# Attention spikes by ScalarE's sign function instead of VectorE's compare

### What does this kernel compute?

```python
xn = layernorm(x)
Q, K, V = (spike(layer_norm(xn @ W.T + b) - 1) for W, b in the three)     # zeros and ones, 16 heads of 16
attn = 16 - hamming(Q, K) + log_pe_bias(N, N)                             # whole numbers
out = spike(einsum("bhlm,bhmd->bhld", attn * scale, V) - 0.5)             # the attention's spikes
s = spike(layer_norm(out @ Wo.T + bo) - 1)                                # the output spikes
ids = argmin(dist2(rms_norm(xn), centroids)); h = rms_norm(xn) @ up_w[ids]
a, g = split(h); ffn = (a * silu(g)) @ down_w[ids] + xn
return x + s * silu(ffn)
```

### Which lines change?

The attention's spikes move from DVE to ACT. ACT's Sign gives -1 or 1, not 0 or 1, so Wo is kept at half its size (-0.5 for -1.0) and the column sums of the halves, eight one-column products beside the fourth transposition, are added to the bias. Sign must never see a zero: DVE finds the smallest whole number that reaches the threshold and takes half from it (`step_n`), in some nine small steps ahead of the first spikes. The product that gives the threshold's constant moves ahead of `attend_near(1, 1)`. ACT's and DVE's programs are put in a new order around this.

```diff
@@ -191,6 +191,9 @@
         m_lo, _ = place("m_lo", [P, D], BF16, at=at_sq[1] + 2 * D)
         neg16, _ = place("neg16", [P, 2], BF16)
         thr2, _ = place("thr2", [P, 2], F32)
+        near3 = r8[:, 4, :].rearrange("p (a b) -> p a b", b=2)
+        below = r8[:, 5, 0:6].rearrange("p (a b) -> p a b", b=2)
+        step_n, _ = place("step_n", [P, 2, 2], F32)
 
 
         row_a, at_ra = zip(*[place(f"row_a{k}", [P, ROWA], F32, at=at_xn[2 * k] if k < 2 else None) for k in range(4)])
@@ -255,6 +258,8 @@
         cols_set, gain_inv = sem("cols_set"), sem("gain_inv")
         ny_kept, bias_n, pick_set = sem("ny_kept"), sem("bias_n"), sem("pick_set")
         sgn = small[:, 0:8]
+        half_sums, way, size, size_inv = small[:, 120:122], small[:, 122:123], small[:, 123:124], small[:, 124:125]
+        sums_kept, step_set = sem("sums_kept"), sem("step_set")
         tables_made = sem("tables_made")
         dve_n, pool_n = sem("dve_n"), sem("pool_n")
         group_n, aggr_done, norm_n, sq_done = sem("group_n"), sem("aggr_done"), sem("norm_n"), sem("sq_done")
@@ -411,7 +416,7 @@
 
             def output_bias():
 
-                pe.wait_ge(bias_n, 10)
+                pe.wait_ge(bias_n, 11)
                 pe.wait_ge(spiked, 3 * (NT - 2))
                 for n in range(DC):
                     for part in range(3):
@@ -431,6 +436,13 @@
 
                 for c in range(DC):
                     last = pe.transpose(xt_bank[:, c * P:(c + 1) * P], xn[k % 4][:, 1 + c * P:1 + (c + 1) * P], ident[:, :])
+                if k == 3:
+                    pe.wait_ge(w_split, 4)
+                    for n in range(DC):
+                        for c in range(DC):
+                            for m, w in enumerate((wo_hi, wo_lo)):
+                                last = pe.matmul(xt_bank[:, D + n:D + n + 1], w[:, c, n * P:(n + 1) * P].bitcast(F32),
+                                                 ones32[:, 0:1], start=(c == 0 and m == 0), stop=(c == 1 and m == 1))
                 last.then_inc(xt_done, 1)
 
             def project(k, i):
@@ -569,8 +581,7 @@
             pe.wait_ge(qt_kept, NT)
             pe.matmul(bank[7][:, 0:D], sum_rows, sc16[:, :], start=True, stop=True).then_inc(sv_done, 1)
 
-            for h in range(DC):
-                attend_near(1, h)
+            attend_near(1, 0)
             pe.wait_ge(m_done, 2)
             pe.wait_ge(neg_made, 1)
             for c in range(DC):
@@ -579,6 +590,7 @@
                 pe.matmul(bank[7][:, c:c + 1], m_lo[:, cs], ones16[:, 0:1], start=False, stop=False)
                 last = pe.matmul(bank[7][:, c:c + 1], sc16[:, cs], neg16[:, 0:1], start=False, stop=True)
             last.then_inc(cvec_done, 1)
+            attend_near(1, 1)
             pe.wait_ge(ld_b, 16)
             for c in range(2):
                 for h in range(DC):
@@ -727,7 +739,7 @@
                 act.wait_ge(w_turned, p + 1)
                 into = w_hi[:, :, p * D:(p + 1) * D] if p < 3 else wo_hi[:, :, :]
                 act.activation(into, source[:, :].rearrange("p (c n) -> p c n", c=DC), ACT.Copy,
-                               scale=1.0 if p < 3 else -1.0).then_inc(w_high, 1)
+                               scale=1.0 if p < 3 else -0.5).then_inc(w_high, 1)
 
             base(0)
             base(1)
@@ -793,9 +805,9 @@
             def ss_out(c, n):
                 return ss[:, bass.ds(c * CH + n, 1), 3:4].rearrange("p a b -> p (a b)")
 
-            def high_parts(e):
-
-                for half in range(DC):
+            def high_parts(e, halves=range(DC)):
+
+                for half in halves:
                     if e == E - 1:
                         act.wait_ge(at_done, DC * NCH // 2 * (half + 1))
                     act.activation(up_hi[:, e, half, :], up_raw[:, e, half, :], ACT.Copy,
@@ -807,12 +819,28 @@
             keep_output_bias()
             high_parts(1)
             act.wait_ge(sums_done, NT)
-            for c in range(NCH - 1):
-                squares_out(c % 2, c // 2)
-                if c == 3:
+
+            def attention_spikes(c):
+                s = c % 2
+                after(act, wo_done, 2 * (c - 1))
+                for h in range(DC):
+                    act.wait_ge(at_done, DC * c + h + 1)
+                    act.activation(a_sp[s][:, h, :], at_bank(c, h)[:, :], ACT.Sign, bias=step_n[:, 0, h:h + 1],
+                                   scale=way).then_inc(at_spiked, 1)
+
+            act.wait_ge(step_set, 1)
+            attention_spikes(0)
+            for c in range(1, NCH):
+                attention_spikes(c)
+                if c == NCH - 1:
+                    high_parts(E - 1, (1,))
+                squares_out((c - 1) % 2, (c - 1) // 2)
+                if c == 4:
                     act.wait_ge(pos_done, 2)
-                if c < NCH - 3:
-                    high_parts(c + 2)
+                if c < E - 2:
+                    high_parts(c + 1)
+                elif c == E - 2:
+                    high_parts(E - 1, (0,))
 
             def turned_high(k, i):
 
@@ -822,7 +850,6 @@
                 act.activation(e_xh[k % 2][:, :, :], bank[7][:, 0:D].rearrange("p (c n) -> p c n", c=DC),
                                ACT.Copy).then_inc(ext_high, 1)
 
-            high_parts(E - 1)
             turned_high(0, 0)
             squares_out((NCH - 1) % 2, NCH // 2 - 1)
 
@@ -898,7 +925,7 @@
             dve.wait_ge(vec_turned, 1)
             V.tensor_copy(vc[:, :], bank[4][:, 0:NV]).then_inc(vec_kept, 1)
             dve.wait_ge(vec_kept, 1)
-            gain = vc[:, G_:G_ + 8]
+            gain, scale = vc[:, G_:G_ + 8], vc[:, SCALE_:SCALE_ + 1]
             V.tensor_scalar(w_raw[:, 0:3, :, D:D + 1].rearrange("p a c n -> p (a c) n"), vc[:, B_:B_ + 6].unsqueeze(2),
                             -1.0, None, ALU.mult)
 
@@ -936,6 +963,8 @@
             def low_part(k, i):
                 t, s = k + RA * i, k % 2
                 dve.wait_ge(hi_done, t + 1)
+                if k == 3:
+                    V.tensor_copy(half_sums, xt_bank[:, D:D + DC]).then_inc(sums_kept, 1)
                 V.tensor_tensor(x_lo[s][:, :, :], xt_bank[:, 0:D].rearrange("p (c n) -> p c n", c=DC),
                                 x_hi[s][:, :, :].bitcast(F32), ALU.subtract).then_inc(lo_done, 1)
 
@@ -951,7 +980,7 @@
 
                 dve.wait_ge(w_high, p + 1 if p < 1 else p + 2)
                 hi, lo = (w[:, :, p * D:(p + 1) * D] if p < 3 else o[:, :, :] for w, o in ((w_hi, wo_hi), (w_lo, wo_lo)))
-                V.scalar_tensor_tensor(lo, source[:, :].rearrange("p (c n) -> p c n", c=DC), 1.0 if p < 3 else -1.0,
+                V.scalar_tensor_tensor(lo, source[:, :].rearrange("p (c n) -> p c n", c=DC), 1.0 if p < 3 else -0.5,
                                        hi.bitcast(F32), ALU.mult, ALU.subtract).then_inc(w_split, 1)
 
             centred(0)
@@ -1005,11 +1034,24 @@
                                            bm.unsqueeze(2).broadcast_to([P, 4, 2]), ALU.subtract)
                 elif part == 4:
                     made = V.tensor_tensor(bc, bc, sgn, ALU.mult)
-                elif part in (5, 7, 9):
-                    at = 4 * (part - 5)
+                elif part == 5:
+                    dve.wait_ge(sums_kept, 1)
+                    made = V.tensor_tensor(bc[:, 6:8], bc[:, 6:8], half_sums, ALU.add)
+                elif part in (6, 8, 10):
+                    at = 4 * (part - 6)
                     made = V.tensor_copy(b16[:, at:at + 8], bc)
+                elif part == 11:
+                    made = V.tensor_scalar(way, scale, 0.0, 2.0, ALU.is_ge, ALU.mult)
+                elif part == 12:
+                    made = V.tensor_scalar(way, way, -1.0, None, ALU.add)
+                elif part == 13:
+                    made = V.tensor_tensor(size, scale, way, ALU.mult)
+                elif part == 14:
+                    made = V.tensor_scalar(size_inv, size, 1e-30, None, ALU.max)
+                elif part == 15:
+                    made = V.reciprocal(size_inv, size_inv)
                 else:
-                    at = 4 * (part - 6)
+                    at = 4 * (part - 7)
                     made = V.tensor_tensor(bc, bc, b16[:, at:at + 8], ALU.subtract)
                 made.then_inc(bias_n, 1)
 
@@ -1056,7 +1098,7 @@
                 for part in range(2):
                     for t in STATS_AT.get(k, ()):
                         stats(t, part)
-                if 0 <= k - 9 < 10:
+                if 0 <= k - 9 < 16:
                     output_bias(k - 9)
                 if 0 <= k - 2 < NT:
                     dve.wait_ge(rs_done, k - 1)
@@ -1105,20 +1147,23 @@
             step(V.tensor_tensor(rt[:, 0, :], rt[:, 0, :], rms, ALU.mult))
             step(V.scalar_tensor_tensor(A, A, -2.0, over_t(ny[:, :]), ALU.mult, ALU.add))
 
-            def attention_spikes(c, halves=range(DC)):
-                s = c % 2
-                after(dve, wo_done, 2 * (c - 1))
-                for h in halves:
```

(34 more changed lines are left out.)

### What did one profiled run look like?

The page is one execution under the profiler, slowest core; times in us unless marked ns, Lnnn a source line. Parts: engine busy times, 40 slices in busy tenths (PEclk is TensorE's granted clock), DMA queues, the critical chain, the costliest instruction groups (busy, mean ns, idle before and its releaser), DMA issues.

```text
span 385.5 us, 9398 instructions
## 1 busy us (share of the span) xinstructions
PE 365.9 (95%) x2583; PEld 309.6 (80%) x2584; DVE 314.4 (82%) x785; ACT 224.9 (58%) x611; POOL 225.8 (59%) x296
## 2 busy tenths in 40 slices
PE   8999999999999999977699999999999999999992
PEld 4888888888877888865588888888888888888881
DVE  6789999998668999997477788887777777787884
ACT  4598788888743343451555555555555655555561
POOL 4677777787601225664456666666666666666643
PEclk9999999999999999999899999999999999999997
DMA  6686768463299121439122222223223222332000
GB/s 221 214 280 199 212 172 280 144 195 114 84 189 237 56 82 29 137 110 298 55 68 75 83 66 73 86 86 95 64 81 94 74 81 86 92 95 63 28 17 0
DMA packets 31874, 45.44 MB, mean 118 GB/s; under 512 B 4113, under 2 KB 25810, under 8 KB 31716
## 3 DMA queue, kind: packets, MB, share of 16 engines
q1 hardware_dynamic: 25200, 29.73, 26.8%
q0 software_dynamic: 6416, 15.26, 13.5%
q10 hardware_dynamic: 228, 0.10, 0.1%
HBM read 36.84 MB, written 15.63 MB: 136 GB/s over the span
## 4 chain that ended last, share of the span: by engine, by line
PE 66%; DVE 16%; DMA 6%; issue 5%; ACT 3%; SPq 1%; POOL 1%; ACTq 0%; DVEq 0%; POOLq 0%
PE bank L646 20%; PE bank L454 16%; PE bank L665 12%; DMA row_a<-rows_a,slot_id 4%; PE bank L629 3%; DVE up_lo L1209 3%; DMA down_sb<-in_down_w 2%; DVE s_out L1201 2%; PE bank L618 2%; DVE a_sp L1113 2%; PE bank L433 2%; ACT d_hi L848 2%; PE bank L519 2%; PE bank L386 1%; PE bank L364 1%
## 5 line engine op out<-in xcount | busy, mean ns | idle before, releaser
L1268 DVE TENSOR_TENSOR d_lo<-down_sb,d_hi 128x1024 fp32r<-128x1024 f32 x38 | 46.6, 1225 | 35.2 <-ACT d_hi L848 35.2
L848 ACT ACTIVATE d_hi<-down_sb 128x1024 fp32r x38 | 40.3, 1060 | 47.8 <-issue 22.6
L1416 POOL DMA_INDIRECT row_a<-rows_a,slot_id x39 | 40.5, 1037 | 45.1 <-DVE e_o L1282 25.4
L1450 POOL DMA_INDIRECT out_x<-e_o,slot_id x39 | 44.8, 1149 | 19.4 <-issue 14.4
L646 PE MATMUL bank<-up_hi,e_xh 128*128 x156 | 52.0, 415 | 0.0
L1422 POOL DMA_INDIRECT row_s<-rows_s,slot_id x39 | 39.5, 1013 | 19.4 <-issue 11.6
L646 PE MATMUL bank<-up_hi,e_xl 128*128 x156 | 48.5, 392 | 1.0 <-DVE e_xl L1220 1.0
L646 PE MATMUL bank<-up_lo,e_xh 128*128 x156 | 48.5, 392 | 0.0
L822 ACT ACTIVATE e_xh<-bank 128x256 fp32r<-128x256 f32 x39 | 15.0, 385 | 39.8 <-issue 16.0
L768 ACT ACTIVATE junk<-bank 128x256 bf16<-128x256 f32 x96 | 35.4, 379 | 4.6 <-PE bank L454 4.3
L646 PEld LDWEIGHTS bank<-up_hi,e_xl 128*128 128x128 f32 x156 | 29.2, 188 | 7.9 <-DVE e_xl L1220 1.5
(11 more groups left out here) (227 smaller groups left out, 985.3 us busy)
## 6 DMA issues: line engine op xcount, KB each, us to landing
up_raw<-in_up_w SPq DMA_DIRECT2D x16, 512.0 KB, 4.1
rows_a<-xn SPq DMA_DIRECT2D x32, 129.0 KB, 2.4
rows_a<-in_x SPq DMA_DIRECT2D x8, 512.0 KB, 13.0
down_sb<-in_down_w SPq DMA_DIRECT2D x8, 512.0 KB, 6.2
xs<-in_x SPq DMA_DIRECT2D x7, 512.0 KB, 4.0
rows_s<-s_out SPq DMA_DIRECT2D x8, 256.0 KB, 2.9
blk_tab<-in_blocks SPq DMA_DIRECT2D x1, 1024.0 KB, 5.2
row_a<-rows_a,slot_id POOLq DMA_INDIRECT x39
```

Of the source, the lines that this page charges most:

```text
L848: act.activation(d_hi[:, :, :], down_sb[:, bass.ds(e, 1), :, :].rearrange("p a c n -> p (a c) n"), ACT.Copy).then_inc(d_high, 1)
L1268: V.tensor_tensor(d_lo[:, :, :], down_sb[:, bass.ds(e, 1), :, :].rearrange("p a c n -> p (a c) n"), (d_hi if k < ST else d_end)[:, :, :].b ...
L1416: G.indirect_dma_start(row_a[s % 4][:, :], None, rows_a, bass.IndirectOffsetOnAxis(ap=slot_id[:, s:s + 1], axis=0), bounds_check=N - 1, oo ...
L1450: G.indirect_dma_start(out, bass.IndirectOffsetOnAxis(ap=slot_id[:, s:s + 1], axis=0), e_o[s % 4][:, :], None, bounds_check=N - 1, oob_is_ ...
```

### What were the times without the change?

| | before |
|---|---|
| time, median of 3 runs | 384.81 us (384.73 to 385.58) |
| profiled execution: its time, its span | 387.33 us, 385.5 us |
| PE, DVE, ACT busy over the span | 95%, 82%, 58% |
| 122 to 176 us: DVE busy | 52.2 of 54 us |
| the same stretch: ACT busy | 23.1 of 54 us |
| PE idle most: 182 to 188 us | 2.02 us busy of 6 |
| DVE pass of the attention spikes, 128x512 (L1113) | 802 ns |
| ACT pass over 128x512 out of PSUM (L863) | 686 ns |
| PE load of 128x128 fp32 weights (L646) | 188 ns |

### Did it help?

Change in run time: -1.1%.

The changed kernel took 381.64 us (median of 4 runs, 381.43 to 381.93) where the kernel before took 385.19 us; the ratio is 0.9894, with a 95% interval of 0.9865 to 0.9924. A repeat beside the experiments gave 0.9909 (0.9880 to 0.9937). It is faster by about 1%, some 3.5 to 4 us.

What follows compares the result with a forecast made beforehand. From 122 to 176 us nearly gapless DVE was taken to bound the kernel, its output spikes delaying SyncE's down-weight loads. 4.4 - 0.5 - 0.7 = 3.2 us gained, giving 381.6 us, between 379.6 and 383.6; faster with 0.86.

Steps and rivals of the forecast that it cites:

- the wait that it named: SyncE, in order: four loads of down weights wait for DVE's output spikes (171.7 us), though PE finished the bank at 166.2 us.
- 4.4 us gained: Output spikes of group 5 at 167.3 us, so SyncE's loads issue near 167.7 instead of 172.1 us.
- 1.2 us of added work: Ahead of and in the projections: 0.5 us for the later first output projection, 0.7 us for products and DVE steps.
- The projections' share: In the projections, PE above 90% busy: eight one-column fp32 products and six more small DVE steps may cost 0.7 us.
- The other term, 0.5 us: Before the first spikes: nine small DVE steps, constant one near product earlier; first output projection from 117.0 to about 117.5 us.
- The landing keeps its length: Down weights, landing at 184.6 us before: loads issued 4.4 us earlier were counted as 4.4 us gained.
- What the loads gain reaches the end: From the loads to the kernel's end: the sum counts their whole 4.4 us, less only the added work.
- The rival, table changes around Sign: ACT changes tables between Sign and Square or Copy in every group, becoming the chain: about 390 us; slower had 0.06.
- ACT's pass: Each of sixteen spike passes costs ACT about 0.69 us, hidden by PE's output projection of the group before.

### Why was the prediction right, and which of its terms were not?

The forecast of 381.6 us met the time, and the wait that it named is the one that went: in the kernel before, SyncE's four loads of down weights stood in its program behind the store of group 5's output spikes, and VectorE (DVE) made those late. The loads went 5.9 us after the last attention bank, which frees their place; in the changed kernel they went 0.06 us after it, 3.9 to 4.4 us earlier counted from PE's fourth transposition of x, an early event that the change leaves alone. With the loads put ahead of that store and nothing else changed, the kernel before got 2.7 us faster (ratio 0.9929, 0.9900 to 0.9958), which is most of the gain of 3.5 to 4.1 us. With the spike passes and DVE's old order put back into the changed kernel, all gain was gone (386.43 us, 1.0019). The Trainium skill's page "DMA: Bandwidth & Descriptors", section "Anatomy of one DMA — SWDGE (gpsimd) path", which is written of GpSimd's transfers, says that DMA engines do not wait on semaphores and that the issuing sequencer does. By that rule a wait in SyncE's program, too, holds back every load behind it; the traces agree, with the loads 0.4 us behind the store's issue before (171.69 and 172.10 us) and 0.06 us behind the last attention bank after.

Two things are missing from that account. PE's last output projections waited 2.15 us for DVE's output spikes before, and not at all in the changed kernel. In the kernel before, PE's wait for the down weights behind it hid that one; with the loads put first and DVE as it was, it stayed and showed: the first down product came 160.5 us after the fourth transposition, 158.5 us in the changed kernel. The prediction has no such term. And the change also put DVE's output spikes of group 5 ahead of two weight splits (2.47 us) that stood in front of them; whether that order alone, with the spikes left on DVE, would have freed the loads was not tried.

The sum was 4.4 us gained less 1.2 us of added work. Counted from PE's fourth transposition, its terms did worse than their total:

1. *Added work ahead of the first output projection, 1.2 us: it was 1.8 to 2.2.* The projections' share was put at 0.7 us and measured 1.3 to 1.7 us. The eight one-column fp32 products, with weight loads of 0.19 us each and put, with six DVE steps, at 0.7 us in all, hold PE for 1.7 us; without them the first attention product came 1.2 us earlier. The other term, 0.5 us, was right in size (the lag from first attention product to first output projection grew by 0.5 us), but it was not nine small steps of DVE. Some 0.4 us of it is PE's wait for DVE's `m_lo`, because the constant's product now stands one near product earlier, and 0.1 us lies right ahead of the output projection, for which ACT's spikes were ready only 0.14 us before it began (118.08 and 118.22 us):

```profile
113.35 0.18 PE L589 MATMUL bank<-ones,m_hi 128*128 128x1 bf16 x1 [0.23 <-DVE m_lo L1135]
```

2. *The loads wait for the output spikes of group 5 also after the change, so 4.4 us gained: it was 6.2.* Those spikes were done 0.9 us after GpSimd's norm, where 1.7 us had been put: at 166.71 us. The last bank was done at 167.09 us and the loads went at 167.15 us: the bank was last. The time from first output projection to the loads fell from 55.1 to 48.9 us.
3. *The landing keeps its length: not in the first trace.* From issue to first use it took 12.7 us before and 10.8 after, but 11.3 us in a second trace of before and 10.0 us with the spikes back on DVE. That scatter is not the change's.
4. *What the loads gain reaches the end: part of it does not.* The first down product came 4.9 to 6.0 us earlier, the fifth tile's rows only 3.8 to 4.3 us, because PE now waits 2.5 us for their gather. That matches the 3.5 to 4.1 us of the timings.

So a cost and a gain that were both too small, and a loss that was not foreseen, cancelled: that the middle of the forecast was met to 0.1 us is luck. The rival, table changes around Sign, did not happen: the profile has one table load, of 1283 ns at the start, as before.

```profile
L828 ACT ACTIVATE a_sp<-bank,step_n,small 128x512 fp32r<-128x512 f32 x16 | 12.1, 777 | 18.5 <-PE bank L543 13.1 <-DVE step_n L1165 5.3
...
L714 ACT ACT_TABLE_LOAD x1 | 1.3, 1283 | 2.8 <-issue 2.8
```

ACT's pass was taken as 0.69 us and measured 0.78 us. The Trainium skill's page "ScalarE: Activation LUTs", section "What ACT_TABLE_LOAD costs", gives 186 ns and 0.833 ns an element, and 93 ns more for each operand that is a column of numbers. By that, an estimate, a 512-wide pass takes 613 ns with none and 799 ns with two; the traces come within 6%, with 580 ns for a plain copy of that width (`e_hh`) and 777 ns for Sign with both scale and bias as columns. The longer pass cost next to nothing here: even with every pass made twice, PE waited for spikes only once, 1.58 us at the first output projection.

What stays open is how the expert tiles share out a gain. Moving the fifth tile's gather forward cut PE's wait there to 0.43 us and brought the next wait of 1.12 us one tile later, with no gain in time (0.9911). Making the gathers of output spikes start 0.8 to 1.0 us earlier, which put the first down product 2.3 us later, changed nothing that could be measured (0.9896); starting them 1.3 to 1.5 us later gave 0.9936 (0.9912 to 0.9960), which the interval of the changed kernel overlaps. Neither the first down product nor the gathers set the end alone.

### What carries over to other kernels?

When an engine that is nearly always busy (here DVE, 52.2 of 54 us) seems to be the bottleneck, look for a queue that works in order behind it: here moving one store behind four loads gave 2.7 us, most of the 3.5 to 4.1 us that moving sixteen passes to another engine gave. Read a predicted gain to the next two waits after the one that is removed, since the second (here the row gathers) sets what is kept. One-column fp32 products are not free: eight of them held TensorE for 1.7 us.

### What did the runs show of the hardware that was not expected?

Towards the end of PE's 2.5 us wait for the fifth tile's rows, the granted clock fell in one trace of the changed kernel and not in the other. The stage windows of the second trace, from us:to us, then us, busy of PE, PEld, DVE, ACT and POOL, the granted clock, DMA share and GB/s:

```profile
192.00:194.00 2.00, 0.34 (x3) 0.35 (x3) 0.53 (x1) 0.00 (x0) 1.70 (x2) 0.85 0.46 108
194.00:196.00 2.00, 2.00 (x11) 2.00 (x10) 0.42 (x1) 0.38 (x1) 1.39 (x3) 0.50 0.18 66
196.00:198.00 2.00, 2.00 (x13) 1.87 (x12) 0.42 (x1) 0.97 (x2) 1.69 (x2) 0.80 0.61 164
```

and of the first:

```profile
194.00:196.00 2.00, 2.00 (x16) 1.82 (x15) 0.77 (x2) 1.08 (x2) 1.65 (x2) 1.00 0.41 101
```

The clock of 0.50 is the lower of the two levels, 1.2 GHz: the four products that take 0.64 us at full clock took 1.05 us. The waits ahead of it were the same to 0.01 us (2.50 us), and why the clock fell in one only stays open. It may be a part of why single executions of one kernel on one chip lay up to 4 us apart (380.9 to 384.8 us); no run tells how much.
